# Cross-attention and block-quantized feed-forward: shorter layer-norm statistics, six slots for activated tiles, a late bias on VectorE, and reordered lists

## The chip, the cores and the metric

One Trainium2 chip, all 8 of its cores, one launch. The rows are split over the cores and nothing is exchanged between them. The metric is the device time in microseconds (us) of the slowest core; lower is better.

## The reference

`x` is (4, 2048, 512), the context is (4, 77, 512). Cut to what is computed:

```python
x = x + xattn(layernorm(x), ctx, mask, Wq, bq, Wk, bk, Wv, bv, Wo, bo)    # softmax over 77 keys
h = block_quant(layernorm(x)) @ block_quant(w_fc).T + b_fc                # 512 -> 2048
h = gelu(h)
x = x + block_quant(h) @ block_quant(w_proj).T + b_proj                   # 2048 -> 512
# block_quant: blocks of 32 along K share an exponent (of their largest magnitude), 3 mantissa bits
```

## The kernel before

Each core has 1024 rows: 8 tiles of 128 rows, in 2 groups of 4. A tile is named T (0 to 7), or by group and place. All loads, stores and transposes by DMA are issued by SyncE (SP) in one list. Every other engine (TensorE, VectorE, ScalarE, GpSimd) likewise walks one list written out by hand at the end of its block, and waits on semaphores; an engine that waits holds up all that stands behind in its list. So the order of these lists is the schedule.

The work, in rough order:

- Keys: `job("k")`, `job("keys")`, `job("key_mean")` on TensorE fold Wq into the keys; `centre_keys` (VectorE) follows; `job("v")` and `values()` (L833, L835) fold Wo into the values. ScalarE copies each result out of PSUM (`job_away`, `values_out`).
- First layer norm: `ln1_bn`, `ln1_aggr` (VectorE), `rstd_1` (GpSimd). Its scale is applied to the scores in `scores_out` (VectorE, L1219), with a mask that GpSimd prepares (`mask_term` L384, `mask_bias` L402).
- Softmax: `exps` (ScalarE), `probs_scale` (GpSimd), `probs_turned` (TensorE), `probs_out` (ScalarE).
- Attention output: `attn_seed` (ScalarE) writes x into one of two PSUM banks, `attend` (TensorE, L891) adds probabilities times values, `attn_out` (ScalarE) copies the sum out and takes the statistics of the second layer norm. It counts in `av_out`.
- `normalize` (ScalarE), and quantization of x and of the weights on VectorE: `quant_max`, then `quant_out` (L1129, L1142), with the power of two from GpSimd (`w_scale`) for the weights.
- `seed(T, u)` (ScalarE, L618) writes the first bias into a half of `fc_ps`, `fc(T, u)` (TensorE, L917) multiplies, `gelu(T, u)` (ScalarE, L630) writes the activated half into a slot of `hid`. There are 4 slots: tile T waits for `hid_out(T - 4)`.
- `hid_max` (VectorE, L1148), `h_scales` (GpSimd, L376, L378), `hid_out` (VectorE, L1155) quantize the tile; `flip` (SP) transposes it by DMA into one of 3 buffers `hqT`. The last tile is quantized in halves (`last_max`, `last_scale`, `last_out`) and transposed on TensorE (`turn("hid", 7, ...)`).
- `proj_seed` (ScalarE, L591), a matmul that adds the second bias (L950), `proj(T, quarter)` (TensorE, L964), `projected` (ScalarE, L636), `store` (SP). Two PSUM banks are shared by the projections and the attention output.
- `block_sums` and `sums_away` prepare one correction row; they need all eight `attn_out`.

Of the kernel before, what the change touches and what calls it, by code (L numbers as in the profile page):

```python
# [6 lines left out]
ALU = mybir.AluOpType  # L7
# [7 lines left out]
P = 128  # L15
# [22 lines left out]
HID_RING = 4  # L38
LN_EPS = 1e-5
# [33 lines left out]
FLIPPED = ALL_TILES - 1  # L73
TURNED_BY_DMA = (0, 1, 2, 3)
# [3 lines left out]
    ("xT0", 0), ("k", 0), ("k", 1), ("k", 2), ("k", 3), ("xT0", 1), ("keys", 0), ("key_mean", 0),  # L78
    ("key_bias", 0), ("xT0", 2), ("xT0", 3), ("v", 0), ("v", 1), ("v", 2), ("v", 3), ("xT1", 0), ("xT1", 1),
    ("xT1", 2), ("xT1", 3),  # L80
# [23 lines left out]
def in_fours(t):  # L104
    return t[:, :].rearrange("p (r f) -> p r f", f=P)

# [5 lines left out]
def xattn_ffn(nc, x, mask, ctxT, WkT, WqN, WvT, WoT, bq, bk, bv, bo, w_fc, b_fc, w_proj, b_proj, out):  # L112
    with ExitStack() as ctx:
# [6 lines left out]
        def sem(name):  # L120
# [41 lines left out]
        minus_mean2 = sb("minus_mean2", [P, ALL_TILES], F32)  # L162
# [7 lines left out]
        hid = [sb(f"hid{i}", [P, WIDE], F32) for i in range(HID_RING)]  # L170
        q_top = sb("q_top", [P, Q_RING, BLOCKS], F32)
# [48 lines left out]
        ln2_summed, ln2_mean_ready, ln2_var, ln2_rstd, ln2_ready = (  # L220
            sem(n) for n in ("ln2_summed", "ln2_mean_ready", "ln2_var", "ln2_rstd", "ln2_ready"))
# [11 lines left out]
        proj_seeded, proj_done, proj_out = (sem(n) for n in ("proj_seeded", "proj_done", "proj_out"))  # L233
        stored = [sem(f"stored{i}") for i in range(2)]
# [10 lines left out]
        def _(sp):  # L245
# [31 lines left out]
            def store(T):  # L277
                g, t = tile_of(T)
                sp.wait_ge(proj_out, T + 1)
                sp.dma_start(out_g[g][:, t, :], x1[g][:, t, :]).then_inc(stored[T % 2], 16)  # L280
# [25 lines left out]

            def last_stores():

                for s in stored:
                    sp.wait_ge(s, 16 * (ALL_TILES // 2))  # L310

            load_rows(0)
            load_part(0)
            load_part(1)
            load("ctx")
            load("columns")
            load("wk")
            load_part(2)
            load_part(3)
            load("wq")  # L320
            load_weights(1)
            load_rows(1)
            load("wv")
            load_weights(2)
            load_mask(0)
            load("wo")
            load("bo")
            load_rows(2)
            load_weights(3)
            load("bias")  # L330
            load_rows(3)
            load_mask(1)
            load_weights(4)
            load_weights(5)
            load("bfc")
            load_weights(6)
            flip_weights(0)
            load_weights(7)
            flip_weights(1)
            flip_weights(2)  # L340
            flip(0)
            flip_weights(3)
            flip(1)
            flip(2)
            store(0)
            store(1)
            for n in range(3, 6):
                flip(n)
            store(2)
            flip(6)  # L350
            for n in range(3, 8):
                store(n)
# [3 lines left out]
        def _(pool):  # L356
# [95 lines left out]
            w_scale("wfc", 0)  # L452
            w_scale("wfc", 1)
            rstd_1(0)
            mask_term(0)
# [5 lines left out]
            rstd_2(0)  # L461
            mask_term(1)
            mask_bias(1)
            rest_of_bias(0)
            rstd_2(1)
            rstd_1(1)
            w_scale("wp", 0)
            probs_scale(2)
# [13 lines left out]
        def _(act):  # L482
# [86 lines left out]
            def attn_out(g, t):  # L569
# [6 lines left out]
                nc.scalar.activation(minus_mean2[:, T:T + 1], sum2[:, T:T + 1], ACT.Copy, scale=-1.0 / E)\  # L576
                    .then_inc(ln2_mean_ready, 1)
                act.wait_ge(ln2_mean_ready, T + 1)
                nc.scalar.activation(bank[:, :], bank[:, :], ACT.Square, bias=minus_mean2[:, T:T + 1],
                                     accum_out=squares2[:, T:T + 1]).then_inc(av_out, 1)  # L580

            def proj_seed(T):
# [4 lines left out]
                elif T == 1:  # L587
                    act.wait_ge(sums_out, 1)
                else:
                    act.wait_ge(proj_out, T - 1)  # L590
# [30 lines left out]
            def gelu(T, u):  # L621

                if u == 0 and T >= HID_RING:

                    act.wait_ge(h_done, T - HID_RING + 1)
# [4 lines left out]
                nc.scalar.activation(hid[T % HID_RING][:, u * HALF:(u + 1) * HALF], fc_ps[u][:, :], ACT.Gelu,  # L630
# [14 lines left out]
            job_away("k", 0)  # L645
            job_away("k", 1)
            set_table(ACT.Exp)
            job_away("k", 2)
            job_away("k", 3)
            job_away("xT0", 1)  # L650
            job_away("keys", 0)
            job_away("key_bias", 0)
            job_away("xT0", 2)
            job_away("xT0", 3)
            turn_away("wfc", 0, 0)
            job_away("v", 0)
            job_away("v", 1)
            turn_away("wfc", 0, 1)
            job_away("v", 2)
            job_away("v", 3)  # L660
            attn_seed(0, 0)
            turn_away("wfc", 1, 0)
            exps(0)
            turn_away("wfc", 1, 1)
            exps(1)
            values_out()
            job_away("xT1", 0)
            probs_out(0)
            job_away("xT1", 1)
            cut_bias(0)  # L670
# [8 lines left out]
            attn_out(0, 2)  # L679
            attn_out(0, 3)  # L680
            normalize(0)
            turn_away("wfc", 2, 0)
# [7 lines left out]
            turn_away("wfc", 3, 1)  # L690
            exps(3)
            seed(0, 1)
            gelu(0, 0)
            probs_out(2)
            seed(1, 0)
            cut_bias(1)
            gelu(0, 1)
            attn_out(1, 0)
            attn_seed(1, 1)
            gelu(1, 0)  # L700
            seed(1, 1)
            seed(2, 0)
            turn_away("x", 1, 0)
            attn_out(1, 1)
            gelu(1, 1)
            attn_seed(1, 2)
            probs_out(3)
            seed(2, 1)
            gelu(2, 0)
# [675 lines left out]
```

## Time and profile before

| what | value |
|---|---|
| median of 3 runs | 145.62 us (145.32 to 152.7) |
| the profiled execution | 146.13 us; its slowest core 1 spans 144.4 us |
| spans of cores 0 to 7 | 141.6, 144.4, 141.0, 143.8, 141.8, 142.6, 142.7, 141.5 us |
| busy share on core 1 | PE 83%, DVE 74%, ACT 65%, POOL 30% |
| the chain that ended last | PE 51%, ACT 24%, DMA 9%, DVE 4% |

The profile's names for the engines are PE and PEld (TensorE's matmuls and weight loads), DVE (VectorE), ACT (ScalarE), POOL (GpSimd), SP and SPq (SyncE and its issuing). The chain follows the last instruction back, at each step to what released it. Busy shares are means over stages with different limits, so the stages are read one by one. What lies outside a span (1.73 us here) belongs to the time but to no engine.

### The profile page before, as it was taken

How to read it: one execution, taken by the hardware profiler on the slowest of the kernel's cores; microseconds unless marked ns; L12 is line 12 of the kernel's file. 1: busy time of each engine (PE TensorE's matmuls, PEld its weight loads, DVE VectorE, ACT ScalarE, POOL GpSimd, SP SyncE). 2: the span in 40 equal slices, each digit the busy share in tenths (PEclk: the TensorE clock that was granted, in tenths of full speed). 3: DMA queues.
4: the chain of work that ended last, by engine and by line, in shares of the span. 5: the costliest groups of instructions: out<-in, count | busy, mean ns of one | idle time of the engine just before them, and what ended most of it. 6: DMA issues, size and time to landing. Idle time of an engine off the chain costs nothing.

```text
span 144.4 us, 1897 instructions; the slowest of 8 cores (141.0 to 144.4 us)
## 1 busy us (share of the span) xinstructions
PE 120.0 (83%) x677; PEld 67.3 (47%) x677; DVE 106.3 (74%) x113; ACT 93.2 (65%) x166; POOL 43.7 (30%) x66
## 2 busy tenths in 40 slices
PE   0099989998985998558676869999999999999990
PEld 0054989997242576322322323544454444445530
DVE  2060387978997917999999979998999969991000
ACT  3010221525989789999999999989885865508321
POOL 7400112037442647071710570058006330300000
PEclk9999999999999699999999987999999999999998
DMA  4889999999999840009704746070748658974103
GB/s 121 173 288 319 288 414 249 312 389 345 304 319 288 236 173 0 0 16 152 275 0 88 143 91 123 0 145 19 140 77 223 114 107 150 168 140 159 73 0 145
DMA packets 31376, 24.42 MB, mean 169 GB/s; under 512 B 24708, under 2 KB 25092, under 8 KB 30728
## 3 DMA queue, kind: packets, MB, share of 16 engines
q1 hardware_dynamic: 31368, 24.31, 63.2%
q8 instruction: 5, 0.08, 0.2%
q14 instruction: 3, 0.02, 0.2%
HBM read 16.22 MB, written 2.10 MB: 127 GB/s over the span
## 4 chain that ended last, share of the span: by engine, by line
PE 51%; ACT 24%; DMA 9%; DVE 4%; issue 4%; SPq 3%; POOL 2%; ACTq 0%; DVEq 0%; POOLq 0%
PE fc_ps L917 13%; PE attn_ps L964 10%; PE proj_ps L964 10%; DMA x<-in_WqN 9%; ACT fc_ps L618 5%; ACT hid L630 3%; PE fc_ps L813 3%; ACT x L573 3%; PE turn_ps L777 2%; ACT wfcT L528 2%; PE attn_ps L935 2%; PE proj_ps L833 2%; PE proj_ps L891 2%; DVE q_raw L1129 2%; ACT xn L607 1%
## 5 line engine op out<-in xcount | busy, mean ns | idle before, releaser
L917 PE MATMUL fc_ps<-wfcT,xqT 128*128 128x512 bf16 x128 | 31.8, 394 | 1.6 <-ACT fc_ps L618 0.8
L917 PEld LDWEIGHTS fc_ps<-wfcT,xqT 128*128 128x128 bf16 x128 | 12.4, 100 | 19.0 <-issue 5.2
L1129 DVE SCALAR_TENSOR_TENSOR q_raw<-w_in,q_mid 128x2048 bf16<-128x2048 f32 x8 | 18.3, 2289 | 2.3 <-POOL q_mid L365 2.1
L630 ACT ACTIVATE hid<-fc_ps 128x1024 f32<-128x1024 f32 x16 | 16.3, 1021 | 4.3 <-PE fc_ps L917 4.2
L1155 DVE SCALAR_TENSOR_TENSOR h_val<-hid,h_val 128x2048 bf16<-128x2048 f32 x7 | 16.0, 2285 | 1.7 <-POOL h_val L378 1.7
L1104 DVE TENSOR_REDUCE q_top<-w_in 128x64 f32<-128x2048 f32 x7 | 16.0, 2280 | 0.8 <-DMA w_in<-in_w_fc 0.8
L618 ACT ACTIVATE fc_ps<-bfc 128x1024 f32<-128x1024 f32 x16 | 16.3, 1027 | 0.1
L1148 DVE TENSOR_REDUCE h_top<-hid 128x64 f32<-128x2048 f32 x7 | 15.8, 2277 | 0.0
L964 PE MATMUL proj_ps<-wpT,hqT 128*128 128x512 bf16 x64 | 15.8, 379 | 0.0
L964 PE MATMUL attn_ps<-wpT,hqT 128*128 128x512 bf16 x64 | 15.1, 379 | 0.0
L376 POOL TENSOR_SCALAR h_pow<-h_top 128x64 f32<-128x64 int16 x7 | 6.9, 982 | 26.6 <-DVE h_top L1148 21.8
L1142 DVE TENSOR_TENSOR q_val<-q_raw,q_mid 128x2048 bf16<-128x2048 bf16 (+1 forms) x12 | 12.6, 1047 | 0.4
L363 POOL TENSOR_SCALAR q_pow<-q_top 128x64 f32<-128x64 int16 x8 | 5.6, 699 | 20.5 <-DVE q_top L1085 12.1
L809 PE MATMUL fc_ps<-ident,xin 128*128 128x128 f32 x32 | 5.2, 294 | 7.1 <-DMA xin<-in_x 7.1
L1085 DVE TENSOR_REDUCE q_top<-w_in 128x16 f32<-128x512 f32 x4 | 2.7, 686 | 11.0 <-DMA w_in<-in_w_fc 11.0
L964 PEld LDWEIGHTS proj_ps<-wpT,hqT 128*128 128x128 bf16 x64 | 6.3, 98 | 7.6
L964 PEld LDWEIGHTS attn_ps<-wpT,hqT 128*128 128x128 bf16 x64 | 6.2, 98 | 6.9
L500 ACT ACTIVATE hid<-fc_ps 128x512 f32<-128x512 f32 x8 | 4.6, 594 | 7.2 <-PE fc_ps L809 7.1
L777 PEld LDWEIGHTS turn_ps<-identb,q_val 128*128 128x128 bf16 x96 | 6.5, 104 | 4.4 <-issue 2.3
L777 PE MATMUL turn_ps<-identb,q_val 128*128 128x128 bf16 x96 | 7.4, 227 | 1.0 <-DVE q_val L1142 0.8
L868 PE MATMUL attn_ps<-identb 128*128 128x512 bf16 x26 | 7.2, 431 | 1.1 <-DVE sc L1219 1.1
L528 ACT ACTIVATE wfcT<-turn_ps 128x1024 bf16<-128x1024 bf16 x8 | 7.9, 1014 | 0.0
(114 smaller groups left out, 207.4 us busy)
## 6 DMA issues: line engine op xcount, KB each, us to landing
w_in<-in_w_proj SPq DMA_DIRECT2D x4, 1024.0 KB, 8.5
w_in<-in_w_fc SPq DMA_DIRECT2D x3, 1024.0 KB, 17.9
xin<-in_x SPq DMA_DIRECT2D x4, 512.0 KB, 16.8
out<-x SPq DMA_DIRECT2D x8, 256.0 KB, 2.6
w_in<-in_w_fc SPq DMA_DIRECT2D x4, 256.0 KB, 8.8
hid<-in_WkT SPq DMA_DIRECT2D x1, 1024.0 KB, 10.6
x<-in_WqN SPq DMA_DIRECT2D x1, 1024.0 KB, 13.6
x<-in_WvT SPq DMA_DIRECT2D x1, 1024.0 KB, 18.6
```

The source lines that it names most:

```text
L528: nc.scalar.activation(dst, src, ACT.Copy).then_inc(turned_out, 1)
L618: nc.scalar.activation(fc_ps[u][:, :], bfc[:, u * HALF:(u + 1) * HALF], ACT.Copy, scale=1.0 / UNSCALE)\
L630: nc.scalar.activation(hid[T % HID_RING][:, u * HALF:(u + 1) * HALF], fc_ps[u][:, :], ACT.Gelu, scale=UNSCALE).then_inc(staged, 1)
L777: mm = nc.tensor.transpose(turn_ps[k % 2][:, j * P:(j + 1) * P], src[:, col:col + P], identb[:, :])
L868: return nc.tensor.matmul(bank[:, :], identb[:, :], identb[:, :].rearrange("p (o n) -> p o n", o=1).broadcast_to([P, E // P, P]), start=Tr ...
L917: mm = nc.tensor.matmul(fc_ps[u][:, j * E:(j + 1) * E], xqT[:, T, c, :], wfcT[:, c, cols], start=False, stop=(c == KC - 1), skip_group_che ...
L964: mm = nc.tensor.matmul(in_fours(bank), hqT[:, T % HQT_RING, c, :], right, start=False, stop=(c == HC), skip_group_check=True)
L1104: nc.vector.tensor_reduce(q_top[:, slot, :], w_in[:, w % W_RING, :].rearrange("p (b j) -> p b j", j=BLK), AX.X, ALU.max, apply_absolute_va ...
L1129: nc.vector.scalar_tensor_tensor(out=q_raw[:, 0:blocks * BLK].rearrange("p (b j) -> p b j", j=BLK), in0=src, scalar=SHRINK, in1=mid[:, :, ...
L1142: nc.vector.tensor_tensor(q_val[:, slot, 0:blocks * BLK].rearrange(shape, j=BLK // 2, w=2), q_raw[:, 0:blocks * BLK].rearrange(shape, j=BL ...
L1148: nc.vector.tensor_reduce(h_top[:, n % 2, :], hid[n % HID_RING].rearrange("p (b j) -> p b j", j=BLK), AX.X, ALU.max, apply_absolute_value= ...
L1155: nc.vector.scalar_tensor_tensor(out=h_val[:, n % H_RING, 0:WIDE].rearrange("p (b j) -> p b j", j=BLK), in0=hid[n % HID_RING].rearrange("p ...
```

## The change

Four things are changed.

1. `attn_out` no longer makes the negative mean with an instruction of its own. The square takes the row sum as its bias and `-512` as its scale, so it is 512² times what it was, and `ln2_spread` divides by 512³. `ln2_shift` takes the factor -1/512 in its own instruction.
2. The activated tiles have six slots: the four of `hid`, and the two groups of `xin` once `attn_seed` has read them. Tiles 4 and 5 wait for `av_seeded` in place of `hid_out`, tiles 6 and 7 for `hid_out` of tiles 0 and 1.
3. For tiles 5, 6 and 7 the second bias is not added by a matmul. Once it has been split for the other tiles, it is loaded again, broadcast over the partitions, and VectorE adds it as it takes the finished sum out of PSUM (`project_late`).
4. Some places in all five lists differ.

```diff
+HID_SLOTS = HID_RING + GROUPS
+LATE = ALL_TILES - 3
+        hid_slots = hid + [rows.rearrange("p t e -> p (t e)") for rows in xin]
@@ attn_out
-                nc.scalar.activation(minus_mean2[:, T:T + 1], sum2[:, T:T + 1], ACT.Copy, scale=-1.0 / E)\
-                    .then_inc(ln2_mean_ready, 1)
-                act.wait_ge(ln2_mean_ready, T + 1)
-                nc.scalar.activation(bank[:, :], bank[:, :], ACT.Square, bias=minus_mean2[:, T:T + 1],
+                nc.scalar.activation(bank[:, :], bank[:, :], ACT.Square, scale=-float(E), bias=sum2[:, T:T + 1],
@@ gelu
-                if u == 0 and T >= HID_RING:
-                    act.wait_ge(h_done, T - HID_RING + 1)
+                if u == 0 and T >= HID_SLOTS:
+                    act.wait_ge(h_done, T - HID_SLOTS + 1)
+                elif u == 0 and T >= HID_RING:
+                    act.wait_ge(av_seeded, TILES * (T - HID_RING + 1))
@@ proj
-                        nc.tensor.matmul(bank[:, :], unscale_rows[:, :], bproj_part[:, :], start=False, stop=False,
-                                         skip_group_check=True)
+                        if T < LATE:
+                            nc.tensor.matmul(bank[:, :], unscale_rows[:, :], bproj_part[:, :], start=False, stop=False,
+                                             skip_group_check=True)
@@ vector
+            def project_late(T):
+                g, t = tile_of(T)
+                if T == LATE:
+                    dve.wait_ge(late_bias_in, 16)
+                dve.wait_ge(proj_done, T + 1)
+                nc.vector.scalar_tensor_tensor(out=x1[g][:, t, :], in0=proj_banks[T % 2][:, :], scalar=UNSCALE,
+                                               in1=bproj_rest[:, :], op0=ALU.mult, op1=ALU.add).then_inc(late_out, 1)
```

The lists, in words, with what moves (a name alone stands for the call in that engine's list):

- SP: `columns` and `wk` go ahead of the weight quarters 0 and 1; `load_rows(1)` ahead of `load_weights(1)`; `load_mask(0)` ahead of `wv`; `bias` ahead of `load_rows(2)`; `load_mask(1)` behind `load_weights(4)`, and `bfc` ahead of `load_weights(5)`; all weight loads ahead of `flip_weights(0)`; `store(0)` and the new bias load ahead of `flip(2)`; `store(1)` behind `flip(3)`; `flip(4)` and `flip(5)` ahead of `store(2)`, and `store(2)`, `store(3)` ahead of `flip(6)`.
- GpSimd: `mask_term(0)` goes ahead of the second `w_scale`; `rstd_1(1)` ahead of `mask_term(1)`; `w_scale("wp", 0)` ahead of `rstd_2(1)`; `rest_of_bias(0)` behind `probs_scale(2)`.
- ScalarE, group 0: `exps(0)` and `cut_bias(0)` go ahead of the turned weights 1; `attn_seed(0, 0)` behind `values_out`; `turn_away("wfc", 2, 0)` and `normalize(0)` ahead of `attn_out(0, 3)`. Group 1: `attn_seed(1, 3)` goes ahead of `seed(3, 0)`; `proj_seed(0)` and `cut_bias(2)` behind `seed(4, 0)`.
- ScalarE, end: `projected(0)` and `proj_seed(1)` go ahead of `gelu(5, 0)`; `gelu(6, 1)`, `seed(7, 1)`, `gelu(7, 0)` ahead of `proj_seed(3)` and `projected(2)`; `gelu(7, 1)` behind `projected(3)` and `proj_seed(5)`.
- TensorE, front: `values()` goes ahead of `ready_bank(0, 0)`; `job("xT1", 3)` and both `turn("wfc", 2, ...)` ahead of `probs_turned(1)`; `probs_turned(3)` and `attend(1, 2)` ahead of `fc(2, 0)`.
- TensorE, end: `fc(6, 1)` goes ahead of `proj(2, 1)`; `fc(7, 0)`, `fc(7, 1)` ahead of `proj(2, 2)`; all of `proj(4)` ahead of `proj(5)`; `turn("hid", 7, 1)` and `turn("hid", 7, 2)` ahead of `proj(6, 0)`.
- VectorE: `ln1_bn(0, 2)`, `ln1_bn(0, 3)` go ahead of the second `quant_max`; `ln1_bn(1, 3)` ahead of the fourth `quant_out`; `quant_max("x", 0)` ahead of `ln2_spread(1)`; `hid_max(6)` ahead of `hid_out(5)`; `hid_out(6)` ahead of `last_max(0)`, and the first half of the last tile ahead of `last_max(1)`.

## Rows read from the trace of the kernel before

**Rows 1.** Spans and granted clocks, cores 1 and 2.

```profile
core 1: 144.4 us, clock 0.973
core 2: 141.0 us, clock 0.995
```

**Rows 2.** Cores 1, 2: stretch, length; PE, PEld, DVE, ACT, POOL; clock, DMA, GB/s.

```profile
85.00:140.80 55.80, 55.73 (x274) 25.62 (x272) 42.22 (x32) 36.86 (x51) 11.83 (x15) 0.97 0.52 108
85.00:140.80 55.80, 52.05 (x260) 24.41 (x265) 40.55 (x30) 35.11 (x46) 11.07 (x13) 0.99 0.52 113
```

**Rows 3.** Core 1, 20 to 35 and 61 to 70: the same columns.

```profile
20.00:35.00 15.00, 14.75 (x149) 14.58 (x148) 12.86 (x18) 5.00 (x10) 4.79 (x7) 1.00 1.00 337
...
61.00:70.00 9.00, 6.67 (x28) 2.70 (x29) 8.90 (x8) 8.92 (x19) 4.14 (x5) 1.00 0.62 116
```

**Rows 4.** Chain that ended last, core 1: start us, us, what.

```profile
85.40 3.34 PE fc_ps L917 x8
88.74 2.66 PE attn_ps L935 x12
...
140.76 0.60 ACT x L636
```

**Rows 5.** Timeline of ACT, core 1: start us, us, instruction, [idle before <-releaser].

```profile
43.95 0.20 ACT L576 ACTIVATE minus_mean<-sum 128x1 f32<-128x1 f32 x1
44.19 0.66 ACT L579 ACTIVATE attn_ps<-attn_ps,minus_mean 128x512 f32<-128x512 f32 x1
...
49.74 0.60 ACT L573 ACTIVATE x<-attn_ps 128x512 f32<-128x512 f32 x1 [0.77 <-PE attn_ps L891]
...
51.89 0.60 ACT L573 ACTIVATE x<-proj_ps 128x512 f32<-128x512 f32 x1 [0.41 <-PE proj_ps L891]
...
87.09 0.19 ACT L579 ACTIVATION_READ_ACCUMULATOR proj_ps<-proj_ps,minus_mean 128x1 f32 x1
```

**Rows 6.** Timeline of DVE, core 1, before and after the scores of group 0.

```profile
31.64 2.29 DVE L1104 TENSOR_REDUCE q_top<-w_in 128x64 f32<-128x2048 f32 x1 [0.83 <-DMA w_in<-in_w_fc]
34.37 0.92 DVE L1219 SCALAR_TENSOR_TENSOR sc<-attn_ps,rstd,mask_add 128x77 f32<-128x77 f32 x4 [0.43 <-POOL mask_add L402]
...
53.67 0.17 DVE L1240 TENSOR_SCALAR var<-squares 128x2 f32<-128x2 f32 x1 [2.90 <-ACT proj_ps L579]
```

**Rows 7.** Timeline of POOL, core 1: the mask steps of both groups.

```profile
32.09 1.26 POOL L384 TENSOR_SCALAR mask_add<-mask_in 128x308 f32<-128x308 int32 x1 [0.15 <-DMA mask_in<-in_mask]
...
48.79 1.26 POOL L384 TENSOR_SCALAR mask_add<-mask_in 128x308 f32<-128x308 int32 x1
```

**Rows 8.** Issues on SP's queue, core 1: Wo, then the second mask.

```profile
16.96 0.62 SPq L296 DMA_DIRECT2D hqT<-in_WoT  x1
...
26.03 0.99 SPq L262 DMA_DIRECT2D mask_in<-in_mask  x1
```

**Rows 9.** DMA from issue to landing, core 1: KB, us; transposes x7, mask of 26.03.

```profile
hqT<-in_WoT SPq DMA_DIRECT2D x1, 1024.0 KB, 18.0
...
hqT<-h_val SPq DMA_TRANSPOSE x7, 4.5
...
mask_in<-in_mask SPq DMA_DIRECT2D x1, 154.0 KB, 15.6
```

**Rows 10.** Timeline of PE, core 1: the values, then the second projection's end region.

```profile
35.56 3.60 PE L833 MATMUL proj_ps<-hqT,vT 128*77 128x512 f32 x8
...
111.12 0.38 PE L950 MATMUL proj_ps<-bproj_part,unscale_rows 128*128 128x512 bf16 x1
111.34 2.75 PE L964 MATMUL proj_ps<-wpT,hqT 128*128 128x512 bf16 x12
```

**Rows 11.** Timeline of DVE, core 1: `hid_out(2)`.

```profile
103.43 2.28 DVE L1155 SCALAR_TENSOR_TENSOR h_val<-hid,h_val 128x2048 bf16<-128x2048 f32 x1
```

**Rows 12.** Core 2: `hid_out(1)` on DVE.

```profile
94.92 2.29 DVE L1155 SCALAR_TENSOR_TENSOR h_val<-hid,h_val 128x2048 bf16<-128x2048 f32 x1
```

**Rows 13.** Core 2: `proj(1)` on PE, which reads it.

```profile
102.48 3.62 PE L964 MATMUL attn_ps<-wpT,hqT 128*128 128x512 bf16 x16
```

More of the change, by code:

```diff
@@ L312, in _ @@
             load_rows(0)
+            load("columns")
             load_part(0)
+            load("wk")
             load_part(1)
             load("ctx")
-            load("columns")
-            load("wk")
             load_part(2)
@@ L343, in _ @@
             flip(1)
+            store(0)
+            load_late_bias()
             flip(2)
-            store(0)
+            flip(3)
             store(1)
-            for n in range(3, 6):
-                flip(n)
+            flip(4)
+            flip(5)
             store(2)
+            store(3)
             flip(6)
-            for n in range(3, 8):
+            for n in range(4, 8):
                 store(n)
@@ L461, in _ @@
             rstd_2(0)
+            rstd_1(1)
             mask_term(1)
             mask_bias(1)
+            w_scale("wp", 0)
+            rstd_2(1)
+            probs_scale(2)
             rest_of_bias(0)
[L465 to L468, printed above, removed]
             probs_scale(3)
@@ L644, in _ @@
             job_away("xT0", 0)
[L645 to L649, printed above, removed]
+            for n in range(0, 4):
+                job_away("k", n)
             job_away("xT0", 1)
             job_away("keys", 0)
-            job_away("key_bias", 0)
+            turn_away("wfc", 0, 0)
             job_away("xT0", 2)
             job_away("xT0", 3)
-            turn_away("wfc", 0, 0)
+            job_away("key_bias", 0)
             job_away("v", 0)
             job_away("v", 1)
+            set_table(ACT.Exp)
+            job_away("v", 2)
             turn_away("wfc", 0, 1)
-            job_away("v", 2)
             job_away("v", 3)
-            attn_seed(0, 0)
+            exps(0)
+            cut_bias(0)
             turn_away("wfc", 1, 0)
-            exps(0)
             turn_away("wfc", 1, 1)
@@ L666, in _ @@
             values_out()
+            attn_seed(0, 0)
+            probs_out(0)
             job_away("xT1", 0)
-            probs_out(0)
             job_away("xT1", 1)
-            cut_bias(0)
             attn_seed(0, 1)
@@ L690, in _ @@
             turn_away("wfc", 3, 1)
+            seed(0, 1)
             exps(3)
-            seed(0, 1)
             gelu(0, 0)
             probs_out(2)
+            cut_bias(1)
             seed(1, 0)
-            cut_bias(1)
             gelu(0, 1)
+            attn_seed(1, 1)
             attn_out(1, 0)
-            attn_seed(1, 1)
+            turn_away("x", 1, 0)
+            seed(1, 1)
             gelu(1, 0)
-            seed(1, 1)
+            attn_out(1, 1)
+            attn_seed(1, 2)
+            gelu(1, 1)
+            probs_out(3)
             seed(2, 0)
[L703 to L707, printed above, removed]
             seed(2, 1)
+            attn_out(1, 2)
             gelu(2, 0)
-            attn_out(1, 2)
+            attn_seed(1, 3)
             seed(3, 0)
-            attn_seed(1, 3)
             normalize(2)
             attn_out(1, 3)
+            gelu(2, 1)
+            gelu(3, 0)
+            seed(3, 1)
+            set_table(ACT.Gelu)
+            seed(4, 0)
+            cut_bias(2)
             proj_seed(0)
-            gelu(2, 1)
-            cut_bias(2)
-            seed(3, 1)
-            gelu(3, 0)
             turn_away("x", 2, 0)
-            seed(4, 0)
             gelu(3, 1)
@@ L1258, in _ @@
             part_max(0)
+            ln1_bn(0, 0)
             part_max(1)
-            ln1_bn(0, 0)
             ln1_bn(0, 1)
@@ L1330, in _ @@
             hid_out(4)
+            hid_max(6)
             hid_out(5)
-            hid_max(6)
+            hid_out(6)
             last_max(0)
-            hid_out(6)
-            last_max(1)
             last_scale(0)
             last_out(0)
+            last_max(1)
             last_scale(1)
             last_out(1)
+            for n in range(5, 8):
+                project_late(n)
 def kernel(x, ctx_1024, mask_BxSxS2_ik0, L0_xattn_Wq, L0_xattn_bq, L0_xattn_Wk, L0_xattn_bk, L0_xattn_Wv,
```

172 lines of the change are left out of this document (88 added, 84 removed).

## The prediction, made before the changed kernel was run

> **What bounds the kernel now.** I read the spans of all cores first. Core 1, the slowest, spans 144.4 us and core 2 141.0, and the slower one has the lower granted clock, 0.973 against 0.995 [rows 1]. So part of what the metric sees is a stretch at half clock that only some cores have.
>
> Next the stretch from 85 to 140.8 us. On core 1 PE is busy for 55.73 of 55.80 us, DVE for 42.22, ACT for 36.86 [rows 2]. The end is one unbroken stream of matmuls, so it gets shorter in two ways only: fewer matmuls, or an earlier start of the stream. On core 2 PE has 52.05 us of work in the same window, because its stream ends earlier.
>
> Before 85 us the picture is another. From 61 to 70, ACT is busy 8.92 and DVE 8.90 of 9.00 us, PE 6.67 [rows 3]. What starts the stream is therefore ACT's list, with DVE's beside it. The chain of waits shows the seam on core 1: `fc(3, 0)` runs from 85.40 for 3.34 us, then the block sums from 88.74 for 2.66 [rows 4]. Twelve matmuls in 2.66 us are 0.22 each, so eight should take 1.77: `fc(3, 0)` ran at the lower of the two clock levels, 1.2 GHz, after gaps of PE. The block sums need all eight `attn_out`, and the last of these ends at 87.28 [rows 5]. So on core 1 the stream was held by ACT until 87.28 and by the slow product for another 1.46 us.
>
> **The mean.** Between the two instructions of ACT that are left, the removed one takes the time from 43.95 to 44.19, 0.24 us, mostly the hand-over to the square [rows 5]. The square still has one operand per row as bias, so its 0.66 stays. There are eight such places, all ahead of 87.28 on an engine that has no idle time: 8 x 0.24 = 1.92 us. VectorE's shift does its factor in the instruction it had, at no cost.
>
> **The front, up to the scores.** On core 1 `scores_out` starts at 34.37, behind a `quant_max` that itself waited 0.83 us for weights and began at 31.64; only 0.43 of idle time is due to the mask [rows 6]. The mask step of 1.26 us started at 32.09 because the mask had just landed [rows 7]. Loaded earlier, the mask is off this path; but it is now ahead of the weights of that `quant_max` in the queue, which come later by its 154 KB: 0.5 us at the 337 GB/s of this stage [rows 3]. DVE's two `ln1_bn` go ahead of a `quant_max`, into time that it has before the key centring. I take nothing, between 0.4 gained and 0.5 lost.
>
> **The values.** Wo is issued at 16.96 and lands 18.0 us later, at 34.96 [rows 8, 9]. The eight matmuls of `values` start at 35.56 [rows 10], behind `ready_bank`, which waits for the scores. Moved ahead of it they start with the landing: 0.6 us. Bounds 0 and 0.7. `exps(0)` and `cut_bias(0)` fill the time in which ACT waited for the bank; `attn_seed(0, 0)` takes the place of the cut behind the values, so the two cancel.
>
> **Attention of group 0.** ACT waited 0.77 and 0.41 us for `attend` on core 1 [rows 5]. In the new lists PE has the two turned weights between the first and the second pair, so it is not idle there, and ACT does a turned copy and `normalize(0)` ahead of the last `attn_out`. I take both waits away, 1.18 us, on core 1; on core 2 there were none to take. Bounds 0 and 1.18. `normalize(0)` earlier is what DVE needs: it sat idle for 2.90 us until 53.67 [rows 6]. With `quant_max("x", 0)` ahead of `ln2_spread(1)` most of that goes, so DVE comes forward as ACT does, by some 3 us.
>
> **The second mask** was issued at 26.03 and landed 15.6 us later, at 41.6, and its step ran at 48.79 [rows 7 to 9]. It now stands behind a weight load that first waits for a buffer. It has 7 us of slack; even with 1024 KB more ahead of it (3.1 us at 337 GB/s) it is hidden. If that cover went, GpSimd's `w_scale` and `rstd_2(1)` behind it would be late too, at once on the path.
>
> **The seam.** By the last `attn_out` the sum on core 1 is 0.6 + 1.92 + 1.18 = 3.7 us. `attn_seed(1, 3)` now stands ahead of `seed(3, 0)`, so `fc(3, 0)` starts well before that `attn_out` and even at half clock ends about with it: up to 1.46 more, 5.2 in all.
>
> **What is late next: the transposes.** `hid_out(2)` ends at 105.71 on core 1, a transpose takes 4.5 us, so the tile is there at 110.2; `proj(2)` reads it at 111.34 [rows 9 to 11]. On core 2 `hid_out(1)` ends at 97.21, so 101.7, and is read at 102.48 [rows 12, 13]. So the stream can overtake DVE by 1.1 or 0.8 us only. With DVE 3.7 us earlier the stream may be 4.8 earlier. I take 4.5, a little under it for the issuing, bounds 3.7 and 5.2.
>
> **Six slots.** In the stream PE waits for nothing, so no `gelu` that waited for `hid_out` was on the path, and by themselves the slots give nothing. They allow `fc(7, 0)` and `fc(7, 1)` ahead of `proj(2, 2)`, and so `hid_max(6)` in a gap of DVE. The price is in the queues: ACT's `projected(2)` now waits for a `proj(2)` that ends behind both products, with `proj_seed(4)`, `projected(3)`, `gelu(7, 1)` behind it; SP's `flip(6)` stands behind `store(2)` and `store(3)`, and its new load behind `store(0)` with `flip(2)` behind it. Laid against the times of the rows above, each finds its cover with about 0.5 us to spare. I take zero, bounds 1 gained, 1 lost.
>
> **The late bias.** A bias matmul starts at 111.12 and its successor at 111.34: 0.22 us, three of them 0.66 [rows 10]. In exchange VectorE does the last step. The same kind of instruction takes 0.23 us for 77 columns out of PSUM (four in 0.92) and 2.28 for 2048 [rows 6, 11], so 0.23 + 435 x 1.04 ns = 0.68 for 512; ACT took 0.60 [rows 4]. Only that of tile 7 is on the path, 0.08 more; DVE has nothing else by then and nothing is queued behind. `proj_seed(7)` waits for tile 5's, among 4 us of other matmuls. Net 0.58. The Trainium skill (VectorE: DVE Perf Modes, The TRN2 errata) gives 120 + N cycles at 0.96 GHz for a source in PSUM, an estimate of 0.66 us; by it this term would be 0.60.
>
> **The sum.** Core 1: 4.5 + 0.58 = 5.1, a span of 139.3. Core 2: 0.6 + 1.92 + 0.58 = 3.1, a span of 137.9. The metric takes the worst of eight cores, and some core may have a half-clock stretch where it costs; core 1 lost 1.46 by one. I add 0.5 for that: 139.8, or 4.6 less than 144.4. The profiled execution was 146.13, so 141.5 by its measure. It is 0.5 above the median, so against 145.62 I predict 141.0 us, 3.2% less.
>
> **The rivals.**
>
> *The lists give nothing, the arithmetic does.* The reordered places cancel (what one call wins, the one it displaces loses), and only 1.92 + 0.58 = 2.5 us stay: 143.1. For it: ACT is at 8.92 of 9.00 us, and no order makes a full engine shorter. Against: the waits of rows 5 and the slow product are idle or lost time, not work. Chance 0.17.
>
> *DVE holds the stream.* If DVE doesn't come forward, the 1.1 us of slack in the transposes is all: 1.1 + 0.58 = 1.7, so 143.9. For it: DVE is as full as ACT [rows 3]. Against: the 2.90 us of idle time [rows 6], which the order can give back. Chance 0.11.
>
> *Slower: the ring of three buffers closes at the end.* `flip(5)` waits for the end of `proj(2)`, which the new order puts behind `fc(7, 0)`, `fc(7, 1)` and half of `proj(3)`; `last_scale(0)` waits for `flip(5)`, and PE has then only `proj(5)` to fill with. Each us by which `proj(2)` ends later than about 0.5 us behind its due time is lost at the end, and it decides the sign from 5.6. Were all of `fc(7)` (16 x 0.22 = 3.5) and another transpose (4.5) to come in line, the cost is 8.0 - 0.5 - 5.1 = 2.4 net: 148.0. Against: the projection's other matmuls can run meanwhile. Chance 0.05.
>
> *The dense stream lowers the clock.* On core 1 the stream's clock is 0.97 and on core 2 0.99 [rows 2], lowered at the seam alone; all eight cores run it at once. A cut to 0.81 over 52 us of matmuls would cost 12 us: 153. The Trainium skill (TensorE: Matmul & The Clock Gate, HAM oscillation) warns of just that, 13/16 of full clock once three cores of a die run dense matmuls. By that rule the stream of before would have it too, and the trace disagrees with 0.97 and 0.99. Chance 0.01.
>
> *It doesn't do what it says* (an order that I misread; no change): 145.6, chance 0.04.
>
> **How the numbers follow.** The forecast keeps 0.62, from 139.4 (5.2, plus 0.5, plus 0.58) to 142.3. The range reaches to the rival of DVE, 144.2. About 2% is what a measurement of this kernel tells from no change; that is 142.7. Below it lie the forecast and a little of the first rival, together 0.72; within 2% the rest of the first, the second, the last and half of the ring, 0.24; above 148.5, 0.04.
>
> **What would show it.** After: no instruction between ACT's sum and its square; the last `attn_out` ends near 83.6 on core 1; `values` start near 35.0; DVE's idle time near 53 is under 1.5 us; the block sums follow the last `attn_out` at once; `hid_out(2)` ends near 102; PE is still gapless to the end, with no bias matmul for tiles 5 to 7, and VectorE's last step takes about 0.7 us. It is wrong if gaps of over 1 us stand in PE's stream, at `proj` on a transpose or at `turn("hid", 7, 0)`, or if the scores of group 0 start after 35.

## The result and the profile after

The changed kernel takes 150.99 us in the median of 6 runs (150.29 to 152.67), the kernel before 146.61 beside it (6 runs): 1.037 times the time, 95% interval 1.026 to 1.048. It is slower, where 141.0 and a gain of 3.2% were predicted. (Ratios leave out runs with a lower clock than others of the same kernel, while core executions are counted below from all runs, among them single executions of before, E2 and E7 in which two to four cores had a mean clock of 0.83 to 0.86.)

The spans of all cores and their granted clocks, after; they answer to [rows 1]:

```profile
core 0: 146.1 us, clock 0.937
core 1: 141.3 us, clock 0.994
core 2: 147.4 us, clock 0.939
core 3: 149.0 us, clock 0.937
core 4: 149.8 us, clock 0.942
core 5: 138.7 us, clock 1.000
core 6: 148.6 us, clock 0.930
core 7: 142.2 us, clock 0.993
```

There are two kinds of core. Cores 1, 5 and 7 have the full clock and span 138.7 to 142.2, near the forecast (139.3 for core 1, which took 141.3). The other five lie at 146 to 150, with clocks of 0.93 to 0.94. In six runs 25 of 48 core executions had a mean clock under 0.96, in each run other cores, and 2 to 6 of the eight in every run; the metric takes the worst.

The next view cuts cores 4, 5 and 0 into stretches, with the columns of [rows 2] (PEclk, DMA share and GB/s are the last three).

```profile
24.00:28.00 4.00, 2.45 (x31) 2.29 (x29) 1.80 (x1) 2.13 (x4) 1.26 (x1) 1.00 1.03 329
28.00:32.00 4.00, 3.08 (x19) 3.08 (x19) 3.10 (x3) 0.00 (x0) 1.09 (x2) 0.74 0.98 373
32.00:36.00 4.00, 4.00 (x20) 4.00 (x20) 3.93 (x8) 0.33 (x1) 1.80 (x2) 0.50 1.06 273
36.00:40.00 4.00, 4.00 (x20) 4.00 (x20) 0.00 (x1) 1.66 (x4) 1.09 (x2) 0.50 0.93 295
40.00:44.00 4.00, 4.00 (x28) 3.72 (x28) 3.70 (x9) 2.00 (x7) 0.91 (x1) 0.55 1.06 384
...
85.00:138.00 53.00, 50.93 (x241) 23.05 (x244) 47.19 (x37) 38.75 (x54) 15.80 (x18) 0.97 0.60 121
```

```profile
28.00:32.00 4.00, 4.00 (x39) 4.00 (x37) 3.42 (x8) 1.66 (x5) 2.24 (x3) 1.00 0.93 233
...
85.00:138.00 53.00, 48.91 (x245) 22.18 (x242) 39.90 (x30) 30.41 (x39) 10.09 (x13) 1.00 0.55 118
```

```profile
12.00:16.00 4.00, 2.66 (x20) 2.42 (x19) 2.56 (x4) 0.42 (x2) 0.32 (x1) 0.89 1.05 355
16.00:20.00 4.00, 4.00 (x21) 4.00 (x21) 3.08 (x2) 0.88 (x3) 0.77 (x2) 0.50 1.03 357
...
28.00:32.00 4.00, 4.00 (x29) 3.93 (x29) 2.56 (x2) 0.85 (x1) 0.00 (x0) 0.50 1.02 306
```

On core 4 the clock goes from 1.00 to 0.50, that is from 2.4 to 1.2 GHz, at about 30 us and stays there until about 43.5, with PE busy for all of it: 20 matmuls in 4 us where core 5 does 39. On core 0 the same happens from about 15 to 32. Before, this stretch ran at 1.00 [rows 3]. So the loss lies in the keys and scores stage, and on both cores the clock falls 1.0 to 1.5 us after PE has taken up work again behind idle time. The timeline of PE on core 4, then on core 5, then on core 0 before and after the change, shows which:

```profile
28.92 2.80 PE L861 MATMUL attn_ps<-keysT,hid 128*128 128x77 f32 x16 [2.48 <-DVE keysT L1222]
...
43.47 2.81 PE L846 MATMUL proj_ps<-hqT,vT 128*77 128x512 f32 x6
```

```profile
25.52 1.95 PE L861 MATMUL attn_ps<-keysT,hid 128*128 128x77 f32 x16
...
33.56 3.61 PE L846 MATMUL proj_ps<-hqT,vT 128*77 128x512 f32 x8
```

The same place before the change, on core 0:

```profile
7.33 6.84 PE L868 MATMUL attn_ps<-identb 128*128 128x512 bf16 x24
14.01 3.69 PE L825 MATMUL fc_ps<-ctx_in,hid 128*128 128x77 f32 x32
```

And after it:

```profile
5.54 6.72 PE L881 MATMUL attn_ps<-identb 128*128 128x512 bf16 x24
13.61 5.68 PE L838 MATMUL fc_ps<-ctx_in,hid 128*128 128x77 f32 x32 [1.34 <-DMA ctx_in<-in_ctxT]
19.93 6.94 PE L826 MATMUL fc_ps<-kT,x 128*128 128x77 f32 x32
```

Core 4 starts the scores 28.92 - 25.52 = 3.4 us after core 5, but needs 14.55 us from there to the values where core 5 needs 8.04. Of the 9.9 us by which the values come later, 3.4 were there when the scores started (2.48 are the wait) and 6.5 are the clock. Two kinds of gap, then:

- Early (cores 0, 2, 6). The 24 warm-up matmuls (L881) start when the first rows of x land, 1.8 us earlier than before on this core, and end at 12.3. The loads that the key products need land only at 13.6 to 14.6 on these three cores. In between PE has nothing: 1.34 us here, 2.03 on core 6. On cores 1, 3, 5 and 7 the same 24 matmuls took 7.5 to 7.8 us in place of 6.7, and no such gap opened. The key product L826 then takes 6.94 us where core 5 takes 3.80.
- Late (cores 3, 4). DVE's list has a `quant_max` ahead of `centre_keys`, and its weights now stand in SP's queue behind `load_rows(1)`, the 512 KB of tiles 2 and 3. The timeline of DVE, core 4 and then core 5:

```profile
26.20 2.29 DVE L1118 TENSOR_REDUCE q_top<-w_in 128x64 f32<-128x2048 f32 x1 [2.27 <-DMA w_in<-in_w_fc]
28.40 0.47 DVE L1222 TENSOR_TENSOR keysT<-keysT,fc_ps 128x308 f32<-128x308 f32 x1
...
40.30 0.91 DVE L1233 SCALAR_TENSOR_TENSOR sc<-attn_ps,rstd,mask_add 128x77 f32<-128x77 f32 x4 [4.29 <-PE attn_ps L861]
```

```profile
21.62 2.29 DVE L1118 TENSOR_REDUCE q_top<-w_in 128x64 f32<-128x2048 f32 x1 [0.34 <-DMA w_in<-in_w_fc]
23.83 0.47 DVE L1222 TENSOR_TENSOR keysT<-keysT,fc_ps 128x308 f32<-128x308 f32 x1
...
31.97 0.91 DVE L1233 SCALAR_TENSOR_TENSOR sc<-attn_ps,rstd,mask_add 128x77 f32<-128x77 f32 x4 [0.54 <-PE attn_ps L861]
```

The weights land after 26 on core 4 and at 21.6 on core 5. The first row of each pair holds up the second. On core 4 the second holds up PE; on core 5 it ends 1.2 us before PE comes to the scores. They come out at 40.30 and 31.97.

The chain of waits at the end, on the undisturbed core 5 (start, us, what):

```profile
108.61 2.21 DVE h_val L1169
110.84 6.30 DMA hqT<-h_val
...
118.48 2.29 DVE h_val L1169
...
135.04 0.69 DVE x L1262
```

In [rows 4], on core 1, this stretch was all PE. Now DVE and the transposes hold it, as the part on what is late next had said; but the transpose on the chain, that of tile 4, takes 6.30 us, where one was priced at 4.5 [rows 9]. The 4.5 is a median, and the kernel before had slower ones already. Its chain on core 0:

```profile
109.76 4.40 DMA hqT<-h_val
...
117.83 5.69 DMA hqT<-h_val
```

The head of the stream after the change on core 5, on PE, and the place of the removed instruction on ACT of core 1, which answers to [rows 5]:

```profile
81.96 2.75 PE L948 MATMUL attn_ps<-wpT,bands 128*128 128x512 bf16 x12 [0.93 <-ACT proj_ps L594]
```

```profile
43.72 0.21 ACT L591 ACTIVATION_READ_ACCUMULATOR x<-attn_ps 128x1 f32 x1
43.96 0.66 ACT L594 ACTIVATE attn_ps<-attn_ps,sum 128x512 f32<-128x512 f32 x1
```

### The profile page after: what moved, and what is told of

Read it like the earlier page. It is cut to its first block, busy times and chain, and to the rows that moved or that the text cites. A ratio compares the mean times of both kernels' runs of the same rounds, so it can differ in the third digit from the quotient of the medians.

```text
span 149.8 us, 1881 instructions; the slowest of 8 cores (138.7 to 149.8 us)
## 1 busy us (share of the span) xinstructions
PE 125.2 (84%) x667; PEld 72.5 (48%) x674; DVE 108.3 (72%) x116; ACT 89.2 (60%) x155; POOL 44.2 (29%) x66
## 4 chain that ended last, share of the span: by engine, by line
PE 26%; DVE 24%; ACT 22%; DMA 16%; SPq 5%; issue 4%; POOLq 0%; POOL 0%; DVEq 0%; ACTq 0%
DMA w_in<-in_w_fc 12%; DVE h_val L1169 7%; DVE h_top L1162 7%; PE fc_ps L838 5%; PE attn_ps L978 4%; PE attn_ps L861 4%; DMA hqT<-h_val 4%; ACT hid L648 3%; DVE q_raw L1143 3%; ACT fc_ps L633 3%; PE turn_ps L790 2%; ACT wfcT L546 2%; ACT xn L622 2%; PE proj_ps L846 2%; PE proj_ps L978 2%
## 5 line engine op out<-in xcount | busy, mean ns | idle before, releaser
L930 PE MATMUL fc_ps<-wfcT,xqT 128*128 128x512 bf16 x124 | 31.0, 393 | 3.3 <-ACT fc_ps L633 2.0
L648 ACT ACTIVATE hid<-fc_ps 128x1024 f32<-128x1024 f32 x12 | 12.1, 1021 | 3.8 <-PE fc_ps L930 3.7
L1169 DVE SCALAR_TENSOR_TENSOR h_val<-hid,h_val 128x2048 bf16<-128x2048 f32 x5 | 11.4, 2285 | 3.0 <-POOL h_val L396 3.0
L861 PE MATMUL attn_ps<-keysT,hid 128*128 128x77 f32 x64 | 10.4, 329 | 2.8 <-DVE keysT L1222 2.5
L861 PEld LDWEIGHTS attn_ps<-keysT,hid 128*128 128x128 f32 x64 | 9.9, 242 | 3.7 <-DVE keysT L1222 2.6
L1162 DVE TENSOR_REDUCE h_top<-hid 128x64 f32<-128x2048 f32 x5 | 11.3, 2277 | 0.0
L515 ACT ACTIVATE vT<-fc_ps,bv_col 128x77 f32<-128x77 f32 x4 | 1.3, 326 | 13.1 <-PE fc_ps L838 13.1
L881 PE MATMUL attn_ps<-identb 128*128 128x512 bf16 x26 | 8.0, 465 | 0.6 <-DVE sc L1233 0.6
```

Of the source, the lines that this page charges most:

```text
L648: nc.scalar.activation(hid_slots[T % HID_SLOTS][:, u * HALF:(u + 1) * HALF], fc_ps[u][:, :], ACT.Gelu, scale=UNSCALE).then_inc(staged, 1)
L861: mm = nc.tensor.matmul(attn_ps[:, t * S2:(t + 1) * S2], xT[g][:, t, c, :], keysT[:, c, :], start=(c == 0), stop=(c == KC - 1))
L881: return nc.tensor.matmul(bank[:, :], identb[:, :], identb[:, :].rearrange("p (o n) -> p o n", o=1).broadcast_to([P, E // P, P]), start=Tr ...
L930: mm = nc.tensor.matmul(fc_ps[u][:, j * E:(j + 1) * E], xqT[:, T, c, :], wfcT[:, c, cols], start=False, stop=(c == KC - 1), skip_group_che ...
L1162: nc.vector.tensor_reduce(h_top[:, n % 2, :], hid_slots[n % HID_SLOTS].rearrange("p (b j) -> p b j", j=BLK), AX.X, ALU.max, apply_absolute ...
L1169: nc.vector.scalar_tensor_tensor(out=h_val[:, n % H_RING, 0:WIDE].rearrange("p (b j) -> p b j", j=BLK), in0=hid_slots[n % HID_SLOTS].rearr ...
```

## The experiments

Theory A: the two gaps let TensorE's clock fall, and the half clock is the cost. B: the loads, and what waits for them, simply come later. C: the new order of the end costs the time. D, formed later: the load of the late bias delays a transpose.

| kernel | median us | to before, 95% | clock < 0.96, core executions | median span of the others |
|---|---|---|---|---|
| before, beside E1 to E13 | 145.0 to 146.5 | 1 | 5 of 368 | 142.0 |
| changed | 150.99 | 1.037 (1.026 to 1.048) | 25 of 48 | 140.7 |
| E1 centre first | 148.69 | 1.029 (1.016 to 1.042) | 5 of 32 | 139.7 |
| E2 more warm-up | 150.0 | 1.038 (1.017 to 1.060) | 10 of 32 | 139.6 |
| E3 both | 142.53 | 0.987 (0.980 to 0.994) | 0 of 32 | 139.6 |
| E13 both, again | 142.82 | 0.986 (0.980 to 0.991) | 0 of 48 | 139.7 |
| E4 before, early loads | 145.5 | 0.999 (0.992 to 1.005) | 2 of 80 | 141.7 |
| E5 before, rows first | 153.6 | 1.055 by medians | 10 of 32 | 143.4 |
| E6 before, gap alone | 149.56 | 1.027 by medians | 6 of 32 | 141.4 |
| E7 before, mean alone | 144.31 | 0.990 (0.986 to 0.995) | 6 of 96 | 140.1 |
| E8 E3, end of before | 145.56 | 1.000 (0.996 to 1.004) | 1 of 80 | 142.0 |
| E11 front of before | 143.72 | 0.989 (0.983 to 0.996) | 0 of 48 | 140.8 |
| E10 E3, bias by matmul | 142.77 | 0.985 (0.980 to 0.990) | 0 of 48 | 140.0 |
| E9 E3, bias load moved | 142.31 | 0.981 (0.974 to 0.988) | 0 of 48 | 139.1 |

**E1, E2, E3, E13.** E1 takes the late gap away, E2 the early one, E3 and E13 both.

```diff
 # E1, E3
-            quant_max("wfc", 1)
             centre_keys()
+            quant_max("wfc", 1)
 # E2, E3
-            warm(24)
+            warm(32)
```

> The changed kernel with centre_keys ahead of the second quant_max in VectorE's list, nothing else. Theory A (two gaps of TensorE in the keys stage let its clock fall; cores 3 and 4 through the gap of 1.6 to 2.5 us before the scores, cores 0, 2 and 6 through the gap of 1.3 to 1.6 us before the key products): the second gap goes, so no core falls to 1.2 GHz after 27 us, but some still fall at 15 us; the worst core stays near 147 to 149, the time 148 to 151. Theory B (the loads and what waits for them arrive later, and the clock only follows): the centring earlier gains the wait for the weights on every core alike, about 1 us of 151. Theory C (the new order at the end costs the time): no change, 151.

> The changed kernel with 32 instead of 24 warm-up products, nothing else; no data comes earlier by it. Theory A: eight products of 0.22 us fill 1.7 us, the gap before the key products is gone on every core and none falls at 15 us; the second gap stays, so one to three cores still fall near 28 us and the time stays at 148 to 151. Theory B: more work of no use and no change, or up to 0.5 us slower, with the early fall of the clock still there. Theory C: no change.

> Both edits together: centre_keys first and 32 warm-up products. Theory A: all eight cores keep the clock at 2.4 GHz from 14 to 46 us, spans of 138 to 142 us like cores 1, 5 and 7 of the changed kernel, time 141 to 143.5, so 2 to 4% faster than before and 5 to 6% faster than the changed kernel. Theory B: about 150. Theory C: about 151.

> The changed kernel with both edits (centre_keys ahead of the second quant_max, 32 warm-up products) once more, so that the three kernels beside it are compared with it on the same chip. It measured 142.5 us, 0.987 of the kernel before. Theory A expects 0.980 to 0.993 again and no core with a mean clock under 0.96; that the first measurement was luck would show as 0.995 or more, or as such cores in over half of the runs.

One edit alone leaves the kernel slower than before (by the medians of all runs 1.015 and 1.024); both make it faster, with no core under 0.96 in 80 core executions. The clock of E3's core 0 in two of the stretches shown above:

```profile
16.00:20.00 4.00, 3.98 (x37) 3.77 (x35) 3.43 (x2) 1.57 (x4) 0.50 (x1) 1.00 1.02 374
...
28.00:32.00 4.00, 4.00 (x38) 4.00 (x37) 3.93 (x8) 1.02 (x5) 0.17 (x1) 1.00 0.99 315
```

E2 adds work to TensorE and E1 only swaps two calls; no load is touched, and the end is as it was. C falls, and B keeps a small share: the time comes down by 8 us, while the median span of the undisturbed cores comes down by 1.1. The one core that fell in E2's profile did it at the late place, behind a wait of 1.73 us for `centre_keys`, as only the early gap was closed; six of E2's ten low cores belong to one run of 154.96 us. E1 fell otherwise than expected: none of its profiled cores fell at 15 us, but cores 2 and 7 did at a third place, the wait for Wv. PE's timeline and the stretch, core 2:

```profile
28.61 1.67 PE L838 MATMUL fc_ps<-ctx_in,x 128*128 128x77 f32 x8 [1.42 <-DMA x<-in_WvT]
```

```profile
28.00:32.00 4.00, 3.39 (x18) 3.39 (x18) 3.05 (x2) 0.33 (x1) 0.80 (x2) 0.62 1.02 392
32.00:36.00 4.00, 4.00 (x20) 4.00 (x20) 3.12 (x7) 0.98 (x4) 2.48 (x4) 0.50 1.03 248
```

**E4, E5, E6.** One cause at a time, on the kernel before.

```diff
 # E4: loads of SP
+            load("columns")
             load_part(0)
+            load("wk")
             load_part(1)
             load("ctx")
-            load("columns")
-            load("wk")
 # E5
+            load_rows(1)
             load_weights(1)
-            load_rows(1)
 # E6
-            warm(24)
+            warm(16)
```

> The kernel before with one part of the change: on SP's list the columns ahead of the first weight quarter, Wk ahead of the second and the context behind it. Theory A: the rows of x land near 4.5 instead of 7 us because less is queued beside them, so the 24 warm-up products end near 12.3 instead of 14.5 us and a gap of over 1 us opens before the key products; on some cores the clock falls at 15 us and these lose 5 to 8 us, so the time is 149 to 153 against 146. Theory B: the same products start with the context at 13 to 14 us as before or a little earlier, and the time is 145 to 146. Theory C: no change from before.

> The kernel before with one place of the change: the second group's rows are loaded ahead of the second weights, which VectorE's second quant_max reads ahead of the key centring. Nothing else is touched. Theory A (a gap of TensorE in the keys stage lets its clock fall): the weights land about 1024 KB / 337 GB/s = 3 us later, VectorE waits for them, the first product of the scores waits with it by over 2 us, and the clock of some of the 32 or more core executions falls to 0.5 from 28 to about 44 us; those cores end 5 to 8 us later, and the median is 148 to 151 if every execution has at least one such core. Theory B (the loads alone): every core ends later by what the scores start later, at most 3 us, no clock under 0.97, median 146 to 149. Rival: the front has slack and nothing is seen, 146.5.

> The kernel before with 16 warm-up products in place of 24 and nothing else: they end about 2.5 us sooner (8 x 0.3), so TensorE stands idle for about 2.8 us ahead of the key products where it was idle for 0.3. No load, no list and no later work is touched, and TensorE does less work than before. Theory A: the idle time alone lets the clock fall to 0.5 at about 15 us until about 30; the keys stage of those cores takes some 5 us longer, and the median is 150 to 154. Theory B (only later loads cost time): 146.5, no change. A third outcome, gap present but clock full and time the same, would say that the gap isn't enough, and A would need another part.

E5, one line of the change, makes the kernel before slower than the changed one is by medians (1.055 against 1.030), and slower than expected. Its rows are those of tiles 2 and 3, 512 KB, half of what the expectation says; the second `quant_max` starts 1.7 us later in the median of the cores. Its core 2, PE and then the stretch behind:

```profile
27.37 1.99 PE L848 MATMUL attn_ps<-keysT,hid 128*128 128x77 f32 x8 [2.90 <-DVE keysT L1208]
```

```profile
24.00:28.00 4.00, 1.10 (x8) 0.86 (x7) 3.27 (x3) 0.83 (x2) 0.90 (x2) 0.85 0.96 259
28.00:32.00 4.00, 4.00 (x21) 4.00 (x21) 3.74 (x3) 1.51 (x2) 0.20 (x1) 0.50 1.05 373
```

Its undisturbed cores are 1.4 us later too, so B has a share there, and a small one. E6 is the cleanest edit: no load is touched, TensorE has eight matmuls less to do, and three of four runs take 149.5 to 149.9, with one to three cores under 0.96 in each. They were not profiled, so where those cores fell isn't seen. In the fourth, the profiled one, waits of up to 1.65 us let no clock fall and it took 144.85. The gap was smaller than the 2.8 us I had expected. E4 was a miss in size: waits of 1.08 to 1.50 us on four cores, only one of which fell, and no change in the median. Early loads alone open the early gap, but seldom far enough.

How far is far enough isn't settled. Over the 14 profiles, taking each core's longest wait of PE from 9 to 32 us: of those over 2 us 4 of 4 were followed by a long stretch at half clock (14 us or more), from 1.3 to 2 us 9 of 13 (7 us or more), from 1.0 to 1.3 us 1 of 9 (10 us), and below that none in this stage (86; seven of those cores had a fall of 2 to 4 us later, between 41 and 56 us). These are counts, not a rule: where a wait stands and what follows it differ among them.

**E7** does the first part alone, as in the diff of the change under `attn_out`.

> The kernel before with the first part of the change alone: the square takes the row sum as its bias, the instruction for the negative mean is gone, the two divisors are changed. Theory of the prediction: eight places of 0.24 us on a ScalarE without idle time, all ahead of the last attn_out, so up to 1.9 us less, ratio 0.987, since the stream behind could start earlier by that and the transposes let it move by 0.8 to 1.1 us only: 0.8 to 1.9, ratio 0.987 to 0.995. Rival: PE's stream and the transposes, or DVE's list, hold it, and less than 0.5 us is seen, ratio above 0.996.

0.990, and the undisturbed core comes 142.0 - 140.1 = 1.9 us earlier. The term of 1.92 was right; the metric's worst core kept 1.4 of it. Four of its six low cores belong to one run of 155.59 us.

**E8, E11** swap half of the lists.

```diff
 # E8: E3 with the lists of before from the block sums on (SP, ScalarE, TensorE, VectorE)
 # E11: the changed kernel with all lists of before up to the block sums, warm(24)
```

> The changed kernel with full clock (centre_keys ahead of the second quant_max, 32 warm-up products), in which all lists from the block sums on are those of the kernel before again (SyncE's flips and stores, ScalarE, TensorE, VectorE); the six slots, the late bias and the front of the changed kernel stay. It tells what the new order of the end is worth beside the kernel with full clock at 142.5. Theory of the prediction (the end order gives nothing by itself, the gain is all from an earlier start and 0.58 from the bias): 142 to 143. Rival 1: the new order is what lets the stream use its earlier start, since VectorE's hid_max and the transposes come sooner in it: 143.5 to 145. Rival 2 (theory C in its weaker form): the new order costs time through the transposes of 6.3 us and the wait for the scales, and the old one is faster, 140.5 to 142.

> The changed kernel in which all five lists up to the block sums are those of the kernel before; the shorter mean, the six slots, the late bias and the new order of the end stay, and the warm-up is the old one of 24. Theory A: no load and no wait of the front is moved, so the clock stays up as in the kernel before, and the time lies 5 to 9 us under the changed kernel's: if the new front is worth nothing at full clock, 142.5, the same as the kernel beside it; by the prediction's terms for the new front (0.6 for the values, 1.18 for attend, 1.46 for the slow product, limited by the transposes) it is 0.5 to 1.5 slower, 143 to 144. Rival: the new end is what costs (theory C), and this stands at 149 or more with full clock in the keys stage.

Against E13, the old end costs 1.5% (2.7 us in the medians, 2.3 in the median span), the old front 0.4% (0.9 and 1.1, with intervals that overlap). E8 is above all that was expected of it (145 at most), E11 within the prediction's terms (143 to 144). So the new end was worth most, and I had given it nothing. E11 speaks against C too: with the new end and the old front no core is under 0.96. But two of its six runs took 148.1 and 149.1, with cores of 146.1 to 147.4 us at 0.965 to 0.983, and neither has a profile. Why shows on core 1 of E8, on POOL and then DVE:

```profile
116.97 0.44 POOL L392 TENSOR_SCALAR h_pow<-h_top 128x64 f32<-128x64 int16 x1 [7.66 <-DMA hqT<-h_val]
```

```profile
118.18 2.29 DVE L1167 SCALAR_TENSOR_TENSOR h_val<-xin,h_val 128x2048 bf16<-128x2048 f32 x1 [5.50 <-POOL h_val L394]
```

The scales of a tile wait for a transpose that took 8.53 us, and `hid_out(5)` for the scales. E8 doesn't separate the order itself from where the late bias is loaded in it, as that load came 3.3 us ahead of this transpose. It has all that E7 has, and yet its median span is 1.9 us longer (142.0 against 140.1).

**E9, E10** test D beside E13.

```diff
 # E9
             flip_weights(3)
+            load_late_bias()
             flip(1)
             store(0)
-            load_late_bias()
             flip(2)
 # E10: LATE = ALL_TILES, no load_late_bias, projected(5..7) back on ScalarE
```

> The same kernel with the load of the late bias moved one place: ahead of flip(1), where the queues stand idle, in place of right ahead of flip(2). Theory D: the load of 256 KB takes 5.9 us to land beside the transpose of tile 2, which then lands after 6.3 us in place of 4.5, and proj(2), the scales of tile 5 and hid_out(6) wait for it; without that 0.4 to 1.1 us of PE's waits go, and the time is 0.3 to 1.0 us less than that of the kernel beside it. Rival: the transpose is slow for another reason (two transposes in line behind stores), it stays at 6 us or above, and nothing changes (within 0.3 us).

> The same kernel without the third part of the change: the second bias is added by a matmul for all eight tiles and ScalarE makes the last step of all; there is no late load. Theory of the prediction: the part is worth 0.58 us, so this is 0.6 slower than the kernel beside it. Theory D: the missing load lets the transpose of tile 2 land after 4.5 us, which gives 0.4 to 1.1 back, so this is between 0.5 faster and 0.2 slower. If the late bias takes work from ScalarE where ScalarE is late, it is more than 0.8 slower.

SP's queue on core 0 of E13 (the second line is the issuing of two transposes), then PE behind it, then the same matmuls on core 0 of E9:

```profile
99.69 0.43 SPq L321 DMA_DIRECT2D bproj_rest<-in_b_proj  x1
101.44 9.00 SPq L279 DMA_TRANSPOSE hqT<-h_val  x2
```

```profile
107.91 1.04 PE L978 MATMUL proj_ps<-wpT,hqT 128*128 128x512 bf16 x4 [1.30 <-DMA hqT<-h_val]
```

```profile
106.59 1.03 PE L978 MATMUL proj_ps<-wpT,hqT 128*128 128x512 bf16 x4
```

In E13 six of eight cores wait there for the transpose, 0.27 to 1.30 us; in E9 and E10 none does. The transpose issued at 101.44, that of tile 2, landed after 6.43 us, and after 4.4 in E9. D holds for the mechanism at this tile; its size is 0.5 us in the medians and 0.6 in the median span. The transpose of tile 4 is another matter: it is issued over 10 us after the late load, about 1.9 us behind a store, and takes 5.5 to 6.3 us on cores 0, 1 and 5 of the changed kernel and E13, 5.0 to 5.6 in E9 and E10. What slows that one isn't tested. E10 equals E13 in the medians: the late bias, with its load where the change put it, is worth nothing there (0.3 in the median span), and with the load moved 0.5. E9 beats both kernels: 0.981 of before, and by the medians 5.7% less than the changed one. Against E13 its interval overlaps, and three of its six runs, at 143.0 to 143.3, lie within E13's range; the waits that are gone are the evidence.

## Why the prediction was wrong, step by step

The step that failed is **"The front, up to the scores"**: "I take nothing, between 0.4 gained and 0.5 lost." It asked what the mask and the third `quant_max`, that of 31.64, do to the time of DVE, and never followed two other things: what PE does between the end of the warm-up and the landing of Wk when x lands sooner, and the second `quant_max`, whose weights now come behind `load_rows(1)`, with `centre_keys` behind it, which PE waits for. That move of 512 KB has no term in the sum; E5 shows it alone at 5.5% by medians. And what the step did price, it priced at its length. On core 1, at full clock, its bounds held: the scores start at 34.76 where they started at 34.37. A wait of 2.5 us on core 4 went with 9.9 us at the values and 11.1 us at the end against core 5. PE was busy for 14.75 of 15.00 us at clock 1.00 in [rows 3]; that was the fact at risk. The Trainium skill (TensorE: Matmul & The Clock Gate, HAM oscillation — how this bites in real kernels) tells of a kernel in which waits for DMA let the clock fall, so that each burst of matmuls starts cold. This trace agrees in kind: 1.00 ahead of core 4's wait and for 1 us behind it, 0.50 from there. I had taken from that page only the loss by a dense stream (the 13/16 stand there under Seeing it yourself, not under the section that the prediction names), and that one didn't come: 0.97 and 1.00 in the last 53 us of cores 4 and 5.

The other steps, at full clock:

- **The mean**: right, 1.92 forecast, 1.9 measured (E7). On core 1 the read of the sum now ends at 43.93 and the square starts at 43.96.
- **The values**: forecast near 35.0; 33.56 on core 5, 35.71 on core 1, where the scores are late.
- **Attention of group 0**: both waits of [rows 5] are gone on core 1. DVE's idle time near 53 is none on core 1 and 1.60 on core 5, forecast under 1.5.
- **The last `attn_out`** ends at 84.46 on core 1 (83.6 forecast) and 81.81 on core 5.
- **The seam**: no slow product, but PE now waits 0.93 us for that `attn_out` on cores 1 and 5, so ACT holds the stream. The block sums start 0.15 us behind it on core 1 (84.61), where they started 1.46 behind it before: of the term of 1.46, 1.31 came.
- **The transposes**: right as what is late next, but sized at 4.5 us. That of tile 2 takes 4.8 to 6.0 us in the changed kernel and 5.9 to 6.4 in E13 (cores 0, 1 and 5), as it stands behind the late bias's own load. That load was left out of the sum; it was in the change, and each moved or added DMA should have been laid beside the transposes. That of tile 4, which is on the chain, takes 6.0 to 6.3, and the kernel before had one of 5.69 on core 0, hidden by the median of 4.5.
- **The late bias**: 0.69 us on VectorE, 0.68 forecast; net 0.58 forecast, 0 measured by the medians, 0.5 with the load moved.
- **Six slots and the order of the end**: taken as zero; E8 makes the order, with the load in its place, worth 2.3 us a core. It keeps the six slots, so what they are worth by themselves wasn't run. The stream starts earlier (2.8 us for the last `attn_out` on core 1), and with the old order it runs into the transposes.

The sum at full clock: E3's slowest core spans 140.5 where 139.8 was forecast. So the forecast's core times were close, but by luck in part: the end's order gave what was put at nothing, and the late bias and the transposes took back. The sign was wrong by the one step above. Two of the conditions that I had named came in: scores of group 0 after 35 (40.30 on core 4, 39.73 on core 0), and, once the clock was repaired, `proj` waiting on a transpose by over 1 us.

None of the rivals was this one. The slower rival, the ring of three buffers, doesn't show: on core 5 all of PE's waits in the last 53 us are 1.05 us, not 8. The clock was a rival only for the dense stream.

## What to carry to other kernels

Where TensorE runs small matmuls back to back at full clock, ask of each moved load and each swapped call whether it opens a wait in that run, and price such a wait by the stretch behind it at half clock (7 to 21 us long here; 13.5 us of it cost core 4 6.5 us), times the chance that one of eight cores has it. A small filler, or a call that feeds TensorE put ahead of one that waits for a DMA, is cheap insurance: 8 more matmuls and one swapped line gave 8 us. And when a step adds a load, lay its landing beside the transfers that are on the path.

## What the hardware showed that I had not expected

Once fallen, the clock stayed at half for long although PE was busy without a pause: on core 4 from 32 to 40 us PE was busy for 4.00 of 4.00 us in both stretches at 0.50, and in E5's core 2 from 28 to 44 in each stretch of 4 us. Waits of nearly one length went either way: 1.56 us on core 1 of the changed kernel and 1.59 on core 6 of E3 let it stand, 1.59 on core 3 and 1.08 on core 7 of E1 didn't. What decides between them stays open. The Trainium skill (TensorE: Matmul & The Clock Gate, What's actually happening) calls the number of slow matmuls at a kernel's start "run-variable"; in this case what changed from run to run is which cores fell in mid-kernel, 2 to 6 of the eight.

A DMA transpose has no fixed price: 4.4 to 4.5 us for most, 4.8 to 6.4 with a load of 256 KB issued 1.7 us ahead of it, 8.53 in E8, where that load and two stores were issued up to 4.2 us ahead.
